# An attention over units of four heads, its loop written out and the order of the products within a step changed

## The diff under test

The loops over units are written out on every engine, so all waits have constant values, and a small count made while the program is built gives each maximum its bank (the one freed earliest) and the value to wait for. Within a step one maximum product now stands first, then the scores, rows 64 to 127 before rows 0 to 63, then at odd steps the values, then the other maximum product. The exponentials have six buffers instead of four, in space that was free. The columns of the maxima are stored in the order of the items, and GpSimd's waits no longer go through a helper with a second wait.

```diff
+UNITS = NB * NG
+PBUFS = 6
...
-        PB = R[:, KS_W + PAIRS_W:KS_W + PAIRS_W + 4 * 2 * BLK]
+        PB = R[:, KS_W + PAIRS_W // 2:KS_W + PAIRS_W // 2 + PBUFS * 2 * BLK]
...
+        def item_at(u, s, second):
+
+            v, i = u + 1 + (2 * s + second + AHEAD) // UNIT_MAX, (2 * s + second + AHEAD) % UNIT_MAX
+            return (v, i) if v < UNITS else None
+
+        def count_banks():
+
+            fill, read, bank_of, free = {}, {}, {}, {}
+            frees = {which: 0 for which in MAXBANKS}
+
+            def take(key):
+                which = min((w for w in MAXBANKS if frees[w] is not None), key=lambda w: frees[w])
+                fill[key], bank_of[key], free[key], frees[which] = len(fill), which, frees[which], None
+
+            def give(key):
+                read[key] = len(read)
+                frees[bank_of[key]] = read[key] + 1
+
+            def item(u, i):
+                take((u, i))
+                give((u, i))
+
+            def sums(u, qh):
+                take(("sums", u, qh))
+                give(("sums", u, qh))
+
+            for i in range(UNIT_MAX):
+                item(0, i)
+            for i in range(AHEAD):
+                item(1, i)
+            for u in range(UNITS):
+                for s in range(STEPS):
+                    for second in range(2):
+                        if item_at(u, s, second):
+                            item(*item_at(u, s, second))
+                    if s == SUMS_AT[0] and u:
+                        sums(u - 1, 1)
+                    if s == SUMS_AT[1]:
+                        sums(u, 0)
+            sums(UNITS - 1, 1)
+            return fill, read, bank_of, free
+
+        FILL, READ, BANK, FREE = count_banks()
...
-            def exp_unit(b, g, first, nxt):
-                u = b * NG + g
+            def exp_unit(u):
+                nxt = u < UNITS - 1
                 for s in range(STEPS):
-                    n = ring(u, s, nxt)
-                    act.wait_ge(M["d_fill"], n + 1)
-                    if not (first and s < 4):
-                        act.wait_ge(M["d_pv"], u * (STEPS // 2) + s // 2 - 1)
+                    step = u * STEPS + s
+                    act.wait_ge(M["d_fill"], ring(u, s, nxt) + 1)
+                    if step >= PBUFS:
+                        act.wait_ge(M["d_pv"], (step - PBUFS) // 2 + 1)
                     pair_of_banks = 2 * (ring(0, s, nxt) % 2)
-                    act.activation(PB[:, (s % 4) * 2 * BLK:(s % 4 + 1) * 2 * BLK], bank(pair_of_banks, 2), ACT.Exp,
-                                   scale=SCALE1).then_inc(M["d_read"], 1)
-                    if s == 1 and not first:
+                    p0 = step % PBUFS * 2 * BLK
+                    act.activation(PB[:, p0:p0 + 2 * BLK], bank(pair_of_banks, 2), ACT.Exp, scale=SCALE1).then_inc(M["d_read"], 1)
...
-            for g in range(NG):
-                exp_unit(0, g, g == 0, True)
-            with act.Fori(1, NB - 1) as b:
-                for g in range(NG):
-                    exp_unit(b, g, False, True)
-            for g in range(NG):
-                exp_unit(NB - 1, g, False, g < NG - 1)
+            for u in range(UNITS):
+                exp_unit(u)
...
-            def max_fill(n):
-
-                if not (isinstance(n, int) and n < 3):
-                    pe.wait_ge(M["d_maxread"], n - 2)
-
-            def max_scores(u, b, slot, i, n, which):
+            def max_scores(u, i):
 
                 pair, t, kh, hh = i // 32, i // 4 % BT, i // 2 % 2, i % 2
+                slot = u % NG
                 if i == 0:
-                    pe.wait_ge(d_loaded[slot], (b + 1) * 8 * 16)
-                max_fill(n)
+                    pe.wait_ge(d_loaded[slot], (u // NG + 1) * 8 * 16)
+                if FREE[u, i]:
+                    pe.wait_ge(M["d_maxread"], FREE[u, i])
                 rows = slice(hh * TILE_ROWS, hh * TILE_ROWS + HR)
                 q0 = (slot * 2 + pair) * S + t * P
                 k0 = (slot * 2 + pair) * S + kh * BLK
-                pe.matmul(bank(MAXBANKS[which]), QS[rows, q0:q0 + P], KS[rows, k0:k0 + BLK], start=True, stop=True)\
+                pe.matmul(bank(BANK[u, i]), QS[rows, q0:q0 + P], KS[rows, k0:k0 + BLK], start=True, stop=True)\
...
-            def scores(u, slot, s, nxt):
+            def scores(u, slot, s, hh, begin, nxt):
 
                 qh, kt, pair = s // 16, s // 2 % BT, s % 2
-                pe.wait_ge(M["d_read"], ring(u, s, nxt) - 1)
+                if begin:
+                    pe.wait_ge(M["d_read"], ring(u, s, nxt) - 1)
                 first = 2 * (ring(0, s, nxt) % 2)
                 k0 = (slot * 2 + pair) * S + kt * P
                 q0 = (slot % 2 * 2 + pair) * S + qh * BLK
-                for hh in range(2):
-                    rows = slice(hh * TILE_ROWS, hh * TILE_ROWS + HR + 3)
-                    last = pe.matmul(bank(first + hh), KS[rows, k0:k0 + P], QM[rows, q0:q0 + BLK], start=True, stop=True)
-                last.then_inc(M["d_fill"], 1)
-
-            def values(u, g, k, nxt):
-
-                qh, kt = k // BT, k % BT
-                pe.wait_ge(M["d_read"], ring(u, 2 * k + 1, nxt) + 1)
-                if k == 0:
+                rows = slice(hh * TILE_ROWS, hh * TILE_ROWS + HR + 3)
+                last = pe.matmul(bank(first + hh), KS[rows, k0:k0 + P], QM[rows, q0:q0 + BLK], start=True, stop=True)
+                if not begin:
+                    last.then_inc(M["d_fill"], 1)
+
+            def values(k):
+
+                u, qh, kt = k // (2 * BT), k // BT % 2, k % BT
+                pe.wait_ge(M["d_read"], ring(u, 2 * k % STEPS + 1, u < UNITS - 1) + 1)
+                if k % (2 * BT) == 0:
                     pe.wait_ge(M["d_vunit"], u + 1)
                 if kt == 0:
                     pe.wait_ge(M["d_osb"], u * 2 + qh)
                 for j in range(G):
-                    s = 2 * k + j // 2
-                    last = pe.matmul(PS[32 * j:32 * j + VW, 6 * BLK:7 * BLK],
-                                     v_unit[g % 2][:, (kt * G + j) * VW:(kt * G + j + 1) * VW],
-                                     PB[:, (s % 4) * 2 * BLK + (j % 2) * BLK:(s % 4) * 2 * BLK + (j % 2 + 1) * BLK],
-                                     start=(kt == 0), stop=(kt == BT - 1))
+                    p0 = (2 * k + j // 2) % PBUFS * 2 * BLK + j % 2 * BLK
+                    last = pe.matmul(PS[32 * j:32 * j + VW, 6 * BLK:7 * BLK], v_unit[u % 2][:, (kt * G + j) * VW:(kt * G + j + 1) * VW],
+                                     PB[:, p0:p0 + BLK], start=(kt == 0), stop=(kt == BT - 1))
                 last.then_inc(M["d_pv"], 1)
 
-            def sums_turn(u, qh, which):
+            def sums_turn(u, qh):
                 pe.wait_ge(M["d_osb"], u * 2 + qh + 1)
-                max_fill(sums_at(u, qh))
-                turn(MAXBANKS[which], o_sb, KT, "d_maxfill")
-
-            def unit(b, g, first, nxt, nxt2):
-                u = b * NG + g
-
-                def take_max(s, second):
-                    i = 2 * s + second + AHEAD
-                    n = max_at(u, s, second)
-                    which = max_at(0 if first else 1, s, second) % 3
-                    if i < UNIT_MAX and nxt:
-                        max_scores(u + 1, b + (g + 1) // NG, (g + 1) % NG, i, n, which)
-                    if i >= UNIT_MAX and nxt2:
-                        max_scores(u + 2, b + (g + 2) // NG, (g + 2) % NG, i - UNIT_MAX, n, which)
-
+                pe.wait_ge(M["d_maxread"], FREE["sums", u, qh])
+                turn(BANK["sums", u, qh], o_sb, KT, "d_maxfill")
+
+            def unit(u):
+                slot, nxt = u % NG, u < UNITS - 1
                 for s in range(STEPS):
-                    scores(u, g, s, nxt)
-                    take_max(s, 0)
-                    if s % 2:
-                        k = (s - 3) // 2
-                        if k >= 0:
-                            values(u, g, k, nxt)
-                        elif not first:
-                            values(u - 1, (g - 1) % NG, STEPS // 2 - 1, True)
-                    take_max(s, 1)
-                    if s == SUMS_AT[0] and not first:
-                        sums_turn(u - 1, 1, sums_at(0, 1) % 3 if nxt else sums_at(u - 1, 1) % 3)
+                    if item_at(u, s, 0):
+                        max_scores(*item_at(u, s, 0))
+                    scores(u, slot, s, 1, True, nxt)
+                    scores(u, slot, s, 0, False, nxt)
+                    step = u * STEPS + s
+                    if s % 2 and step >= 3:
+                        values((step - 3) // 2)
+                    if item_at(u, s, 1):
+                        max_scores(*item_at(u, s, 1))
+                    if s == SUMS_AT[0] and u:
+                        sums_turn(u - 1, 1)
                     if s == SUMS_AT[1]:
-                        sums_turn(u, 0, sums_at(0 if first else 1, 0) % 3 if nxt else sums_at(u, 0) % 3)
+                        sums_turn(u, 0)
                     if nxt and s in TURN_AT:
```

(163 more changed lines are left out.)

## The computation

```python
q, k, v = (split_heads(_mlp(x, ...)) for q, k, v)        # (4, 16, 1024, 8) each
attn = jnp.einsum('bhqd,bhkd->bhqk', q, k) * scale
attn = jax.nn.softmax(attn, axis=-1)
out = jnp.einsum('bhqk,bhkd->bhqd', attn, v)
out = out.transpose(0, 2, 1, 3).reshape(Bx, Nx, C)
return out @ proj_w + proj_b
```

## Where the time went without the edit

| | before |
|---|---|
| time, median of 3 | 1683.21 us |
| profiled execution | 1682.45 us, span 1680.7 us |
| busy share of the span | PE 86%, VectorE 64%, ScalarE 57% |
| maxima, reductions L1710 | 1024, 635.9 us busy, mean 0.682 us each, 42.8 us idle before them |
| maxima, products L1126 | 1024, 348.6 us busy |
| scores, products L1155 | 1024, 266.6 us busy |
| values, products L1168 | 2048, 269.5 us busy |
| exponentials L782 | 512, 498.2 us busy, 128.8 us idle before them |

### One profiled run, no edit

The page is one execution under the profiler, slowest core; times in us unless marked ns, Lnnn a source line. Parts: engine busy times, 40 slices in busy tenths (PEclk is TensorE's granted clock), DMA queues, the critical chain, the costliest instruction groups (busy, mean ns, idle before and its releaser), DMA issues.

```text
span 1680.7 us, 24494 instructions
## 1 busy us (share of the span) xinstructions
PE 1445.2 (86%) x7356; PEld 625.4 (37%) x7356; DVE 1067.7 (64%) x2627; ACT 955.7 (57%) x1264; POOL 323.3 (19%) x455
## 2 busy tenths in 40 slices
PE   4776499999979997999999999999999986409992
PEld 2555355555546662122222222222222224306661
DVE  3442566655533325899999998999999806513334
ACT  1342376676644441288888887788888883104551
POOL 4001100000044431000000000000000003753552
PEclk9996599999989997599999999999999996559996
DMA  9910000000003324000000000000000010133425
GB/s 290 193 58 1 0 1 1 1 1 1 1 16 82 89 77 113 0 20 20 20 20 20 20 20 21 2 20 20 20 20 1 1 51 14 51 88 79 108 55 167
DMA packets 67581, 74.95 MB, mean 45 GB/s; under 512 B 8272, under 2 KB 54385, under 8 KB 67071
## 3 DMA queue, kind: packets, MB, share of 16 engines
q1 hardware_dynamic: 63103, 65.39, 14.6%
q0 software_dynamic: 4352, 8.02, 1.6%
HBM read 37.38 MB, written 36.75 MB: 44 GB/s over the span
## 4 chain that ended last, share of the span: by engine, by line
PE 58%; DVE 23%; issue 9%; POOL 4%; ACT 3%; DMA 2%; DVEq 1%; SPq 0%; POOLq 0%; ACTq 0%
DVE m L1710 17%; PE banks L1168 8%; PE banks L1126 7%; PE banks L1009 5%; PE banks L1077 4%; PE banks L1320 4%; PE banks L1328 3%; PE banks L1155 3%; PE banks L876 3%; PE banks L877 3%; PE banks L878 3%; PE banks L870 3%; POOL slot_rows L600 2%; PE banks L894 2%; PE banks L1032 1%
## 5 line engine op out<-in xcount | busy, mean ns | idle before, releaser
L1710 DVE TENSOR_REDUCE m<-banks 128x1 f32<-128x512 f32 x1024 | 635.9, 682 | 42.8 <-PE banks L1126 38.8
L782 ACT ACTIVATE shared<-banks 128x1024 f32<-128x1024 f32 x512 | 498.2, 1022 | 128.8 <-PE banks L1155 127.3
L1126 PE MATMUL banks<-shared 48*128 48x512 bf16 x1024 | 348.6, 405 | 22.4 <-DMA shared<-k_parts 9.9
L1155 PE MATMUL banks<-shared 51*128 51x512 bf16 x1024 | 266.6, 387 | 7.8 <-ACT shared L782 3.5
L1168 PE MATMUL banks<-shared,v_unit 128*9 128x512 f32 x2048 | 269.5, 598 | 0.9 <-ACT shared L782 0.5
L1126 PEld LDWEIGHTS banks<-shared 48*128 48x128 bf16 x1024 | 81.0, 94 | 433.1 <-DVE m L1710 406.7
L1586 DVE TENSOR_TENSOR shared<-shared,banks 128x512 f32<-128x512 f32 x128 | 87.9, 687 | 94.3 <-ACT shared L712 76.6
L1009 PE MATMUL banks<-shared,moe_w 128*128 128x512 f32 x288 | 146.7, 592 | 0.0
L703 ACT ACTIVATE shared<-banks 128x512 f32<-128x512 f32 x144 | 85.8, 596 | 89.2 <-PE banks L878 89.1
L858 ACT ACTIVATE shared<-banks,ffn_b 128x360 f32<-128x360 f32 x96 | 53.8, 560 | 109.5 <-PE banks L1320 108.5
L876 PE MATMUL banks<-part,up_lo 128*128 128x512 f32 x144 | 106.1, 737 | 0.0
(11 more groups left out here) (253 smaller groups left out, 1901.3 us busy)
## 6 DMA issues: line engine op xcount, KB each, us to landing
slot_rows<-far_row SPq DMA_DIRECT2D x1, 8910.0 KB, 63.9
shared<-slot_rows SPq DMA_DIRECT2D x16, 556.9 KB, 6.5
q_parts<-shared SPq DMA_DIRECT2D x48, 128.0 KB, 2.3
k_parts<-shared SPq DMA_DIRECT2D x48, 128.0 KB, 2.3
shared<-q_parts SPq DMA_DIRECT2D x64, 96.0 KB, 2.5
shared<-k_parts SPq DMA_DIRECT2D x64, 96.0 KB, 2.7
token_rows<-zero_row SPq DMA_DIRECT2D x1, 4096.0 KB, 75.9
shared<-token_rows SPq DMA_DIRECT2D x16, 256.0 KB, 5.5
```

What stands on the lines that cost most here:

```text
L782: act.activation(PB[:, (s % 4) * 2 * BLK:(s % 4 + 1) * 2 * BLK], bank(pair_of_banks, 2), ACT.Exp, scale=SCALE1).then_inc(M["d_read"], 1)
L1126: pe.matmul(bank(MAXBANKS[which]), QS[rows, q0:q0 + P], KS[rows, k0:k0 + BLK], start=True, stop=True)\
L1155: last = pe.matmul(bank(first + hh), KS[rows, k0:k0 + P], QM[rows, q0:q0 + BLK], start=True, stop=True)
L1710: dve.tensor_reduce(m_2[:, col:col + 1], bank(MAXBANKS[which]), AX_X, ALU.max).then_inc(M["d_maxread"], 1)
```

## Measured

Slower: a run takes 2.1% more time than it did.

The changed kernel takes 1719.12 us (median of 4 runs, 1716.86 to 1720.95) against 1683.80 us of the kernel before (median of 4, 1682.82 to 1684.66): a ratio of 1.0209, 95% interval 1.0196 to 1.0221. It is slower by 35 us.

The account below looks back on a forecast made before the run. The prediction took a circle through three banks between TensorE and VectorE in the second attention as the bound; +37 us for longer circles and -5 us for the loop's stall made +32 us, forecast 1714 us, range 1694 to 1728.

Parts of the forecast that it names:

- The pace is a circle through three banks, not VectorE's own: Second attention's steady steps: a circle through three banks, about 2.48 us per pair, sets the pace, versus 2.40 us reducing alone.
- Both score products enter the circle, one costs nothing, the other 0.21 us: Odd steps, ahead of the values: one score product runs beside the first maximum, the second cannot, growing the circle 0.21 us.
- Of eight pairs of steps in half a unit two don't pay, 177 x 0.21 = 37 us: Second attention: about a quarter of 236 circles hold division or turned maxima and don't pay; some 177 do, costing 37 us.
- Writing out the loops gains 5 us: Loop's second pass: writing out the loop removes its stall, 3.71 + 1.32 = 5.0 us of VectorE's idle time.
- The sum, +37 - 5 = +32 us: Whole kernel: 37 us lost to longer circles less 5 us gained from the loop's stall, 32 us slower.
- Six buffers give nothing: Buffers of the exponentials: six give no gain, since the exponentials wait for scores, not for space.
- The way to the other side: Scores only fill TensorE's wait for a bank, the circle keeps its length, only the stall goes: 1678 us; chance faster 0.19.

## Looking back

### Why the prediction was right on the side and the size, and which term was short

The prediction was 1714 us, 1694 to 1728, with a chance of 0.76 for slower; measured were 1719.12 us against 1683.80 before, a ratio of 1.0209 (1.0196 to 1.0221). The main cause is one score product, the one in rows 0 to 63 of the array, that the new order puts between the first maximum product of an odd step and the product with the values, in the rows of that maximum. With this product alone ahead of the maximum the kernel took 1677.27 us, with the other product ahead instead 1717.70 us, and with the whole order put back 1676.83 us.

- **The pace is a circle through three banks, not VectorE's own.** Right. A reduction (0.68 us) frees a bank, the first maximum product goes in, the values follow, the second maximum product comes 1.30 us after the first and takes 0.39 us, and VectorE needs it four reductions on. Before, reductions start 0.60 us apart and every fourth 0.67 us; after, every fourth 0.88 us. The Trainium skill, Perfetto Trace Analysis, section Optimization Strategy, says that the same gap repeating on the engine that should be full can mean too little SBUF or PSUM for the next tile; the trace agrees as far as the gap goes, 0.20 us of VectorE's idle time ahead of most fours, and no run here had more banks.
- **Both score products enter the circle, one costs nothing, the other 0.21 us.** Right, and shown by exchanging them (1677.27 against 1717.70 us): with the product of the other rows in the circle the values follow the maximum after 0.32 us, with that of the same rows after 0.54 us. ScalarE's exponentials, to which the profile puts this wait, are not its cause: in the changed kernel the last of them ends about 0.03, 0.6 or 2.04 us before the values, by the place in the unit, and the distance stays 0.53 or 0.54 us. The circle grew from 1.30 to 1.52 us between the maxima, a pair of steps from 2.47 to 2.69 us. The Trainium skill, TensorEngine Tiling (Array Packing), section Tiling Modes, says that tiles of the array work independently, so that different ones can run weight loads and matmuls in parallel; the trace agrees: a maximum in rows 0 to 63 and a score product in rows 64 to 127 both start at 1003.99 us, while two products in the same rows start 0.23 us apart.
- **Of eight pairs of steps in half a unit two don't pay, 177 x 0.21 = 37 us.** This term was short: seven pay. Half a unit takes 21.09 us with the order put back and 22.54 in the changed kernel, 1.45 more. By the starts of the reductions in the two traces, the six pairs that were counted grew by 0.21 to 0.24 us each. The pair with the division, taken as free because it already took longer, grew by 0.19: VectorE waits 0.20 us for a late second maximum in this pair too, just ahead of the division (the reduction at 762.34 us). The pair with the turned maxima was free, as forecast: VectorE's wait there went from 0.60 to 0.78 us, but the reduction ahead of it no longer comes 0.22 us late, and the stretch takes 2.06 us (749.54 to 751.60) where it took 2.11 (999.68 to 1001.79 with the order put back). There are 29.5 halves that have maxima (944 of 32 each), and 29.5 x 1.45 = 43 us. From the start of the first reduction to the end of the last, the traces give 718.47 us for the changed kernel and 675.54 with the order put back: 42.9 us.
- **Writing out the loops gains 5 us.** Right in kind, but small. With the old order in the written-out kernel the same stretch takes 675.5 us against 682.9 before: 7.4 us, and the whole kernel 6.3 us less. The two halves round the start of the loop's second pass took 25.0 and 22.9 us (reductions from 1024.93 to 1049.93 and on to 1072.79) instead of 21.2, which is 5.5 us; the 16 halves inside the loop, at 21.20 us each against 21.09 written out, are most of the rest.
- **The sum, +37 - 5 = +32 us.** The traces give +42.9 - 7.4 = +35.5 us, and 35.3 were measured. Both terms were short, by 6 and by 2 us, on opposite sides; that the sum came within 4 us is in part luck.
- **Six buffers give nothing.** No run here had the buffers alone; with them, the old order and the written-out loops the half is 21.09 us, which is that of the written-out units before, with four buffers. They gave nothing there.
- **The way to the other side**, that the scores fill time in which TensorE waits anyway, did not come: TensorE does wait, between 740 and 1340 us it is busy for 542 us of 600 after and 585 before, but its waiting lies ahead of the first maximum (0.35 us in a pair of steps, for a reduction), and what stands behind that is on the path whatever idle time stands ahead of it.

### What to carry to other kernels

Where a few buffers go back and forth between two engines, write down the circle: from a buffer's release to the product that the other engine needs last, with everything that the in-order engine does in between. An engine that has waits to spare can still pay for an instruction put into that stretch, and not for one put ahead of it or beside it in other rows of the array: here one product made the difference between 1677.27 and 1717.70 us. A pace of a few per cent above an engine's own, hidden in a mean, can be the sign that the circle is already closed, as here, where every fourth reduction started 0.67 us after its neighbour and the others 0.60: look at the starts one by one.

### What was not expected of the hardware

Cutting the values' product into two halves of 256 columns took TensorE 2 x 0.55 = 1.10 us instead of 0.98. The changed kernel with its values so cut, the second half behind the second maximum, was expected at 1663 us and took 1698.08.

Inside the loop the multiplication of the division started 0.39 us after the start of the reciprocal, in the written-out units 0.29 us; both pairs are from the kernel before (VectorE's timeline, the loop first):

```profile
1101.39 0.25 DVE L1721 RECIPROCAL o_rec<-banks 128x16 f32<-128x16 f32 x1
1101.78 0.29 DVE L1724 TENSOR_TENSOR attn<-banks,o_rec 128x128 f32 x1
...
1249.65 0.25 DVE L1721 RECIPROCAL o_rec<-banks 128x16 f32<-128x16 f32 x1
1249.94 0.29 DVE L1724 TENSOR_TENSOR attn<-banks,o_rec 128x128 f32<-128x128 f32 x1
```

In the loop its destination and the semaphore value that it waits for are counted from the loop's variable; in the written-out units both are constants. Which of the two costs the time no run shows. The 0.10 us is nearly the whole difference of the halves, 21.20 against 21.09 us.
